# Two-layer graph attention and an eight-expert feed-forward layer on one core: an edge loop with blocks half as long and twice as many buffers

## The edit

A block has 256 edges of each stream in place of 512, and there are 208 blocks in a phase in place of 104. Buffers with one slot per unrolled block (`kv`, `qz`, `mask`, `top`, `run_v`, `run_d`) have eight slots of half the size. One turn of the unrolled loop still covers the same edges, with eight bodies in place of four. The number of gathers, each of 128 edges, does not change. The loads of q and of the two masks of a block count on one semaphore in place of two.

```diff
-TAIL_BLOCKS = 8
+TAIL_BLOCKS = 16
...
-STEP = 512
+STEP = 256
 TPB = STEP // P
-UNROLL = 4
+UNROLL = 8
...
-EARLY = 1
+EARLY = 2
...
-            mask_b = sb("mask_b", [BLOCKS, STREAMS, 2, STEP], BF16)
+            mask_b = sb("mask_b", [PAIRS, STREAMS, 2, 2, STEP], BF16)
...
-        q_in = [edge_sem(f"q_in{u}") for u in range(UNROLL)]
-        mask_in = [edge_sem(f"mask_in{u}") for u in range(UNROLL)]
+        BLOCK_LOADS = 16 * (1 + STREAMS)
+        q_mask_in = [edge_sem(f"q_mask_in{u}") for u in range(UNROLL)]
...
-                            sp.dma_start(qz[:, u, :, :], qz_blocks[b - BLOCKS * layer]).then_inc(q_in[u], 16)
+                            sp.dma_start(qz[:, u, :, :], qz_blocks[b - BLOCKS * layer]).then_inc(q_mask_in[u], 16)
                             for s in range(STREAMS):
                                 sp.dma_start(mask[HC * s:HC * (s + 1), u, :, :].rearrange("p m c -> p (m c)"),
-                                             mask_t[s, b - BLOCKS * layer].partition_broadcast(HC)).then_inc(mask_in[u], 16)
+                                             mask_t[s, b - BLOCKS * layer].partition_broadcast(HC)).then_inc(q_mask_in[u], 16)
...
-                        pe.wait_ge(q_in[u], 16 * i + 16)
+                        pe.wait_ge(q_mask_in[u], BLOCK_LOADS * i + BLOCK_LOADS)
...
-                        dve.wait_ge(mask_in[u], 32 * i + 32)
+                        dve.wait_ge(q_mask_in[u], BLOCK_LOADS * i + BLOCK_LOADS)
```

More of the change, by code:

```diff
@@ L242, in build @@
             zeros = sb("zeros", [P, EP * HC // P // 32])
-            dst_b = sb("dst_b", [BLOCKS, STREAMS, STEP], I32)
-            prev_b = sb("prev_b", [BLOCKS, STREAMS, STEP], I32)
-            mask_b = sb("mask_b", [BLOCKS, STREAMS, 2, STEP], BF16)
+            PAIRS = BLOCKS // 2
+            dst_b = sb("dst_b", [PAIRS, STREAMS, 2, STEP], I32)
+            prev_b = sb("prev_b", [PAIRS, STREAMS, 2, STEP], I32)
+            mask_b = sb("mask_b", [PAIRS, STREAMS, 2, 2, STEP], BF16)
             w1t = sb("w1t", [P, KC, PROJ])
@@ L276, in _ @@
                 sp.dma_start(samples_i[:, :], d["samples"].partition_broadcast(P)).then_inc(samples_in, 16)
-                sp.dma_start(dst_b[:, :, :], d["dst"].rearrange("(s b c) -> b s c", s=STREAMS, c=STEP)).then_inc(edges_in, 16)
-                sp.dma_start(prev_b[:, :, :], d["prev"].rearrange("(s b c) -> b s c", s=STREAMS, c=STEP)).then_inc(edges_in, 16)
+                sp.dma_start(dst_b[:, :, :, :], d["dst"].rearrange("(s b k c) -> b s k c", s=STREAMS, k=2, c=STEP)).then_inc(edges_in, 16)
+                sp.dma_start(prev_b[:, :, :, :], d["prev"].rearrange("(s b k c) -> b s k c", s=STREAMS, k=2, c=STEP)).then_inc(edges_in, 16)
                 sp.dma_start(x_sb[:, :, :], d["x"].rearrange("(i p) c -> p i c", p=P)).then_inc(x_in, 16)
@@ L291, in _ @@
                         for s in range(STREAMS):
-                            sp.dma_start(mask_t[s], mask_b[:, s, :, :].rearrange("b m c -> b (m c)")).then_inc(masks_out, 16)
+                            sp.dma_start(mask_t[s].rearrange("(b k) c -> b (k c)", k=2),
+                                         mask_b[:, s, :, :, :].rearrange("b k m c -> b (k m c)")).then_inc(masks_out, 16)
                     sp.dma_start(fill[m], zeros[:, :].unsqueeze(1).to_broadcast([P, 32 // FILLS, EP * HC // P // 32])).then_inc(filled[m % len(filled)], 16)
-                last = sum_t[EP - 2 * STEP * TAIL_BLOCKS:EP, :].rearrange("(p k n) c -> p k (n c)", p=P, k=TAIL_BLOCKS // 2)
-                sp.dma_start(last, zeros[:, 0:16 * ROW].unsqueeze(1).to_broadcast([P, TAIL_BLOCKS // 2, 16 * ROW])).then_inc(cleared_out, 16)
+                last = sum_t[EP - 2 * STEP * TAIL_BLOCKS:EP, :].rearrange("(p k n) c -> p k (n c)", p=P, k=TAIL_BLOCKS // 4)
+                sp.dma_start(last, zeros[:, 0:16 * ROW].unsqueeze(1).to_broadcast([P, TAIL_BLOCKS // 4, 16 * ROW])).then_inc(cleared_out, 16)
                 sp.wait_ge(fill_wanted_set, 1)
@@ L428, in _ @@
                 dve.wait_ge(edges_in, 32)
-                step(dve.tensor_tensor(mask_b[:, :, 0, :], dst_b[:, :, :], prev_b[:, :, :], ALU.is_equal))
-                step(dve.memset(mask_b[0:1, 1, 0, 0:1], 0.0))
-                step(dve.tensor_scalar(mask_b[:, :, 1, :], mask_b[:, :, 0, :], -NEG, NEG, ALU.mult, ALU.add))
+                step(dve.tensor_tensor(mask_b[:, :, :, 0, :], dst_b[:, :, :, :], prev_b[:, :, :, :], ALU.is_equal))
+                step(dve.memset(mask_b[0:1, 1, 0, 0, 0:1], 0.0))
+                step(dve.tensor_scalar(mask_b[:, :, :, 1, :], mask_b[:, :, :, 0, :], -NEG, NEG, ALU.mult, ALU.add))
                 dve.sem_inc(masks_made, 1)
```

## The program it belongs to

```python
def _transformer_conv(x, edge_index, Wq, bq, Wk, bk, Wv, bv, Ws, bs):
    q = (x @ Wq.T + bq).reshape(N, H, C)          # H = 4, C = 16
    k = (x @ Wk.T + bk).reshape(N, H, C)
    v = (x @ Wv.T + bv).reshape(N, H, C)
    logits = (q[dst] * k[src]).sum(-1) * (1.0 / sqrt(C))
    m = segment_max(logits, dst)
    e = exp(logits - m[dst])
    denom = segment_sum(e, dst)
    alpha = e / (denom[dst] + 1e-16)
    return segment_sum(v[src] * alpha[..., None], dst).reshape(N, HC) + x @ Ws.T + bs
...
x = x + sigmoid(relu(conv2(relu(conv1(layernorm(x))))) @ Wo.T + bo)
x = x + experts(layernorm(x))                     # 8 experts of three 256x256 layers, all used
```

## Baseline

| what | value |
|---|---|
| time, median of three | 3354.59 us |
| profiled execution: its own time, its span | 3357.76 us, 3356.0 us |
| busy: TensorE, VectorE, ScalarE, GpSimd | 81%, 68%, 41%, 55% |
| 170 to 1210 us (first edge phase): TensorE, VectorE, ScalarE, GpSimd busy | 831.48, 777.20, 310.27, 786.22 us of 1040 |
| 1360 to 2340 us (second edge phase): the same | 795.65, 749.23, 305.90, 741.61 us of 980 |
| granted TensorE clock in the two stretches | 0.53 and 0.52 of full speed |
| share of the DMA engines in the two stretches | 0.51 and 0.52 |
| a scan of VectorE over 128x512 (L708, L737, L741) | 1.26 to 1.28 us |
| the first ScalarE activation of a block, 128x512 (L752) | 0.630 us |

### Profiler output for the unedited kernel

One profiled execution on the slowest core, in us unless ns is written; L12 is line 12 of the kernel. 1 busy time (PEld: TensorE's weight loads), 2 busy tenths in 40 slices (PEclk: granted clock), 3 DMA queues, 4 the chain that ended last, 5 costly groups with the idle time before them and its releaser, 6 DMA issues. The chain is left out here.

```text
span 3356.0 us, 44939 instructions
## 1 busy us (share of the span) xinstructions
PE 2724.6 (81%) x13145; PEld 2318.2 (69%) x13145; DVE 2290.3 (68%) x3474; ACT 1390.5 (41%) x2768; POOL 1834.1 (55%) x1935
## 2 busy tenths in 40 slices
PE   1568787887878865588888788888689999999999
PEld 1446666666666654466666666666579999999998
DVE  4367777777777763577777777777656666666655
ACT  7422232332323321233333333333267667767765
POOL 6677777777777767777777777777410000000000
PEclk9855555555555555555555555555589999999999
DMA  9554555554555532455545555555300000000000
GB/s 374 202 138 134 134 135 136 131 138 133 135 136 131 137 73 75 127 141 142 141 137 142 140 140 143 140 138 142 89 17 12 15 26 12 15 26 7 17 12 12
DMA packets 365089, 358.78 MB, mean 107 GB/s; under 512 B 58803, under 2 KB 297698, under 8 KB 364982
## 3 DMA queue, kind: packets, MB, share of 16 engines
q1 hardware_dynamic: 191718, 170.36, 16.4%
q0 software_dynamic: 62832, 125.63, 16.0%
q10 hardware_dynamic: 110432, 61.47, 6.0%
HBM read 246.63 MB, written 110.66 MB: 106 GB/s over the span
## 5 line engine op out<-in xcount | busy, mean ns | idle before, releaser
L164 POOL DMA_INDIRECT kv<-kv_table,ix x1664 | 1573.7, 946 | 507.2 <-issue 507.2
L658 PEld LDWEIGHTS kT<-identity,kv 128*128 128x128 f32 x832 | 180.5, 217 | 778.1 <-DMA kv<-kv_table,ix 610.2
L658 PE MATMUL kT<-identity,kv 128*128 128x128 f32 x832 | 343.0, 418 | 458.7 <-DMA kv<-kv_table,ix 458.7
L752 ACT ACTIVATE drop<-rise 128x512 f32<-128x512 f32 x208 | 131.1, 630 | 1254.5 <-DVE rise L728 1254.5
L682 PE MATMUL restT<-pick,top 128*128 128x8 f32 x1664 | 469.9, 356 | 0.0
L681 PEld LDWEIGHTS restT<-pick,run_d 128*128 128x128 f32 x1664 | 465.7, 339 | 0.0
L682 PEld LDWEIGHTS restT<-pick,top 128*128 128x128 f32 x1664 | 444.8, 326 | 0.0
L734 DVE TENSOR_TENSOR wv<-vT,ex 128x512 f32<-128x512 f32 x208 | 143.9, 692 | 439.9 <-PE vT L671 427.4
L1481 DVE TENSOR_TENSOR hid_lo_x<-full_x,hid_hi_x 128x448 fp32r<-128x448 f32 x448 | 276.9, 623 | 229.5 <-ACT hid_hi_x L1351 228.4
L1351 ACT ACTIVATE full_x<-psH_x,offset_x,scale_x 128x448 f32<-128x448 f32 x448 | 335.7, 749 | 178.1 <-PE psH_x L1193 178.1
L665 PE MATMUL logit<-kq,head_sum 128*128 128x512 f32 x416 | 396.5, 1057 | 10.5 <-DVE kq L712 10.5
(11 more groups left out here) (235 smaller groups left out, 5478.3 us busy)
## 6 DMA issues: line engine op xcount, KB each, us to landing
running_sums<-rows ACTq DMA_DIRECT2D x208, 288.0 KB
qz<-q_at_starts SPq DMA_DIRECT2D x208, 256.0 KB, 3.3
mask<-masks SPq DMA_DIRECT2D x416, 128.0 KB, 3.7
q_at_starts<-zeros SPq DMA_DIRECT2D x16, 1664.0 KB, 18.5
kv<-kv_table,ix POOLq DMA_INDIRECT x1664
x_sb<-in_x SPq DMA_DIRECT2D x1, 6272.0 KB
kv_table<-proj SPq DMA_DIRECT2D x14, 448.0 KB, 3.1
x_x<-in_x POOLq DMA_DIRECT2D x7, 896.0 KB, 5.8
```

The source lines that it names most:

```text
L164: pool.indirect_dma_start(kv[:, b % UNROLL, j, 2 * HC * s:2 * HC * (s + 1)], None, kv_t, bass.IndirectOffsetOnAxis(ix[:, b, n:n + 1], 0)). ...
L658: pe.transpose(kT[u % 2][:, P * j:P * (j + 1)], kv[:, u, j, 0::2], identity[:, :])
```

## Forecast, written ahead of the run

The prediction took GpSimd's gathers still to bind, just, ahead of the VectorE and ScalarE ring. From 3354.6 us it took 14 us for phase ends and gave back 3 for loop turns: 3344 us, range 3332 to 3410.

## Timing with the edit

The kernel now needs 1.5% more time.

The changed kernel takes 3404.7 us (median of seven runs, 3403.99 to 3406.37) beside 3355.28 us for the kernel before: a ratio of 1.0148, 95% interval 1.0137 to 1.016, so 49 us more. Its profiled execution has a span of 3404.8 us.

The account below looks back on a forecast made before the run.

Parts of the forecast that it names:

- The gathers set the pace: Edge phases: GpSimd starts one gather every 1.25 us without a pause, so the floor is 5.0 us per half block.
- The ring of VectorE and ScalarE: Edge phases: loop from wv through rise to the next wv, 8.2 us at 512 columns, forecast 4.8 to 5.0 halved.
- The gain at the ends of the phases: Pipeline drains at both edge phases' ends: half blocks drain in roughly half the time, freeing about 2 and 12 us.
- I give back 3 us for turns of the loop whose overhead no longer hides.: Turns of the loop: overhead that no longer hides costs 3 us, set against the gain of 14 us.
- The strongest way to the other side: Edge phases: ring takes 5.2 us a half block, 83 us over 416, less 14: 3424 us; slower given 0.33.

## Afterwards

### Why the prediction was wrong

**The main cause.** The prediction was 3344 us, faster than the kernel before, and the kernel took 3404.7 us beside 3355.3, slower. The missing 61 us come from one wait that the prediction did not see. In each of the 24 turns of the second edge phase that load an expert weight, ScalarE comes to the copy of this weight about 4 us before the weight has landed. Its copies to `rows` stand behind it: they empty the buffer that TensorE needs for its next results. TensorE starts 3 us late, and with it VectorE. Such a turn took 42.93 us in place of 40.13, in all 67 us. With the weight load issued some seven half blocks earlier, and half blocks kept, the kernel took 3339.0 us; with only ScalarE's copy moved four half blocks later, it took 3340.6 us. Either gives back about 65 us. That these times lie within 5 us of the prediction is partly luck, as misses in its other terms cancel.

**The gathers set the pace, one in 1.25 us, and their number stays: right to within 4 us.** They still start every 1.25 us in the first edge phase, and without the wait GpSimd takes as long over the second as before: 1041.1 us from the first gather to the last beside 1041.0, a turn 40.15 us beside 40.13.

**The ring of VectorE and ScalarE closes in 4.8 to 5.0 us, and the gathers still bind, just: nearly right, but on the wrong side.** The ring is the way from VectorE's product `wv` (v times its weights) over VectorE's scans to `rise` (how far each logit lies from the running maximum), and from there through four ScalarE activations to the next `wv`. It closes in 5.03 us, 3.43 from the start of `wv` to the end of `rise` (3.35 forecast) and 1.60 from there to the next `wv` (1.65). In the first phase the starts of `wv` lie 5.013 us apart on average and those of four gathers 4.994, so it is the ring that binds, by 0.02 us a half block or 4 us in the phase. With the early load and one of the four ScalarE activations left out the kernel took 3334.3 us, 4.7 us less, 3.7 of them by the start of the second phase. Halving the columns does not halve an instruction: a tensor_tensor went from 0.69 to 0.42 us and a scan from 1.27 to 0.74. The Trainium skill names an overhead in each Scalar and DVE (VectorE) instruction beside the work, in the page "Perfetto Trace Analysis", section "Optimizing Scalar/DVE Operations"; these durations agree with it.

**The gain at the ends of the phases, 2 us in the first and 12 in the second: right in sum, 14 forecast and 19 measured, wrong in its parts.** In the second phase, with the wait away, the way from the last gather to the expert stage is 20.1 us in place of 30.1 (2379.66 to 2399.74 beside 2388.33 to 2418.38). In the first the next phase's gathers start 8.9 us earlier and not 2 (0.9 us of that is there already when the first phase starts). The prediction held the first phase's end to be GpSimd's, busy with result gathers to 1231.9 us. But VectorE's part of the node phase does not wait for all of those; it starts at 1226.11 in place of 1234.10 us, and GpSimd goes on gathering beside it until 1240.3, as the changed kernel's trace shows:

```profile
1226.11 0.81 DVE L951 MEMSET hT_n<- 1x896 f32 x1 [5.51 <-POOLq L888]
...
1239.30 1.00 POOL L171 DMA_INDIRECT fin_n<-running_sums,end_row  x1 [0.30 <-issue]
```

**The step that failed: "I give back 3 us for turns of the loop whose overhead no longer hides."** The thought was right, the size was not: what a turn no longer hides was 67 us (24 times 2.80). It was put down as a rest of 3 us, with no reason given for the size and no look at what happens once a turn. The wait could have been read beforehand: in the trace of the kernel before ScalarE idles 95.6 us in front of its 24 copies of expert weights. In whole blocks that wait costs nothing: with the early load and whole blocks the kernel took 3355.3 us beside 3357.5. A block lasts 10 us, the ring needs 8.2, and in the turn read the copies to `rows` behind the wait were done 1.5 us before TensorE came to its next results (1929.74 and 1931.29 us). In half blocks the wait is still 4 us. The path from the freed slot through three loads to the start of the weight's copy shrinks little with the block, from 6.4 to 5.6 us (medians of 24), and the ScalarE activations that run beside it get shorter too. But the work that can hide the wait is halved: a half block is 5 us, and the ring, at 5.03, has no slack with which to catch up.

**The strongest way to the other side named the ring at 5.2 us a half block, 3424 us.** The time came near that by luck, on another road. On average a half block of the second phase did take 42.93 / 8 = 5.37 us, but in the timeline seven of eight take 5.0 and one takes 7.7 (1943.01 to 1950.74 us between two starts of `wv`). A mean over a phase cannot tell the two apart; the rows of what happens once a turn can.

### What to carry to other kernels

When the blocks of a pipeline are cut smaller, list everything that does not get smaller with them: fixed costs of instructions, and also loads that are issued and awaited once per turn. A wait that costs nothing today, on an engine that is mostly idle (ScalarE was 41% busy), can have its price when the blocks get shorter, because everything behind it on that engine is late with it: here 4 us cost nothing with blocks of 10 us and 2.8 us with blocks of 5. Issue such a load some blocks earlier, or put its consumer some blocks later in the turn: either made this slower kernel faster than the one before, at 0.9946 and 0.9956 of its time.

### What was not expected of the hardware

The same wait of ScalarE, 95.6 us in all before and 97.1 us after, cost nothing that can be seen in one kernel (3355.3 us without it beside 3357.5) and 67 us in the other, so the idle time of an engine in front of a DMA says nothing of its price by itself. And the first and second edge phases of the kernel before, with the same 832 gathers, took 1037.4 and 1041.0 us from the first gather to the last, less than 0.2 us a turn apart, although a load of 256 KB and two more passes over 512 columns come on top in most turns of the second.
